# A two-layer decoder on one core: first tile on its own loads, mixture-of-experts rows finished in slot order

## The chip, the cores and the metric

The kernel runs on one core of a Trainium2 chip. A core has five engines with instruction queues of their own: TensorE (PE, matmuls; its weight loads are listed as PEld), VectorE (DVE), ScalarE (ACT), GpSimd (POOL) and SyncE (SP, here only the issuer of transfers). Every engine works through its own program in order and waits on semaphores for the others. The metric is the device time of one execution in microseconds (us); less is better.

## The reference

Two decoder layers over x of 2 x 512 tokens of width 256, with a context of 2 x 1024. Each sub-layer is followed by a LayerNorm of x plus the sub-layer's output:

```python
x = _layernorm(x + _L0_attn_ref(x, ...))          # attention between the 16 heads of one token
x = _layernorm(x + _L0_xattn_ref(x, ctx_1024, ...))
x = _layernorm(x + _L0_ffn_ref(x, ...))           # quantised gated FFN
x = _layernorm(x + _L1_attn_ref(x, ...))          # causal self-attention, 16 heads
x = _layernorm(x + _L1_xattn_ref(ctx_1024, x, ...))
x = _layernorm(x + _L1_ffn_ref(x, ...))           # mixture of experts
```

The first and the last sub-layer are what the change touches. The first begins with a projection with bias, `qkv = x @ W_qkv + b_qkv`. The last routes each of the N = 1024 tokens to one of E = 8 experts, and each expert keeps fewer than C = 128 of its tokens, in token order:

```python
logits = x @ Wr + br
probs = softmax(logits); gate = max(probs); idx = argmax(probs)
mask = one_hot(idx, E); pos = cumsum(mask, axis=0) * mask
mask = mask * (pos < C); gate = gate * sum(mask)
expert_in[e, c] = gate * x of the token with idx e and pos c
h = relu(expert_in @ W1[e] + b1[e]); eo = h @ W2[e] + b2[e]
out[n] = gate * eo[idx, pos]                      # zero for a token that was not kept
```

## The kernel before

Tokens lie in eight row tiles of 128 (one token per partition): X holds x row by row, xT holds it transposed. The program is written engine by engine, in queue order; nothing reorders it. The stages follow one another: the per-token attention over eight tiles (about 0 to 160 us of the span, VectorE in a long loop of products and sums over 4096 columns, lines 249, 1494 and 257), the cross-attention in two passes over the batches (to about 490), the FFN (to 610), the self-attention in two passes (to 755), the x-attention over eight tiles (to 828) and the mixture of experts.

**The start.** SP loads all of xT (1 MB), Wqkv (0.75 MB) and the two biases, broadcast to 96 partitions. TensorE, VectorE and ScalarE wait for all four loads (`stage_a`, 64). Tile 0 is multiplied with a bias row as a matmul of one row; for the other tiles VectorE splits the bias in three bf16 parts (lines 1433 to 1438) which enter through one matmul of 96 rows. SP issues the context's loads only when the four have landed.

**Clearing the slots.** After the FFN, SP stores a zero tile over `slot_in`, the DRAM buffer of 8 x 128 expert slots (line 539).

**The mixture of experts.** After the last x-attention tile, LayerNorm 4 is closed for rows 4 to 7 (moments, one power on GpSimd for the reciprocal root, line 1889, four normalisations, line 1466). TensorE transposes all rows, multiplies the router weights with xT in two halves (8 x 512), ScalarE adds the bias, TensorE turns the logits back, and VectorE routes all eight tiles at once (lines 1801 to 1829): maximum, one-hot, gate, and, after TensorE's count of earlier tokens, each token's slot. ScalarE multiplies the rows with the gate (line 1405); GpSimd scatters eight tiles of 128 rows to `slot_in` with indirect transfers (line 2052); SP loads them back in slot order in four parts (line 559). While this goes on TensorE runs 66 dummy matmuls (`busy`). Per expert: TensorE transposes 128 rows (line 1063), VectorE copies them, TensorE multiplies with W1, ScalarE applies relu and bias, TensorE multiplies with W2, VectorE adds b2 (line 1842) and SP stores the result to `slot_out`. When all eight are stored, GpSimd gathers the rows back in token order (line 2057), VectorE adds gate times row to X (line 1845), takes the moments (lines 1459 and 1460), and the last LayerNorm follows in two halves; SP stores the eight tiles.

Of the kernel before, what the change touches and what calls it, by code (L numbers as in the profile page):

```python
# [46 lines left out]
          "cos", "sin", "ident", "upper", "causal_neg", "slot_cols", "expert_ids"]  # L47


def build(nc, t, out):  # L50
    ctx = ExitStack()
    with ctx:
# [75 lines left out]
        bias = spare[0:BR, 3072:4096]  # L128
        bias_parts = [R4[0:BR, 2560 + 512 * k:3072 + 512 * k].bitcast(BF16) for k in range(3)]
# [26 lines left out]
        def scratch(name, n):  # L156
# [3 lines left out]
        slot_in = nc.dram_tensor("slot_in", (NE * CAP + T, D), F32, kind="Internal").ap()  # L160
        slot_out = nc.dram_tensor("slot_out", (NE * CAP, D), F32, kind="Internal").ap()
# [3 lines left out]
            "stage_a", "ctx", "qk0", "ropes", "consts", "ffn", "l1", "moe", "moe2", "misc", "masks", "xw", "xctx", "moe_w")}  # L165
# [3 lines left out]
        done = sem("out_stored")  # L169
# [136 lines left out]
        gx = R1[:, 0:2048].rearrange("p (t n) -> p t n", t=NT)  # L306
        rows = R1[:, 2048:4096].rearrange("p (e n) -> p e n", e=NE)
        eo = R1[:, 4096:6144].rearrange("p (e n) -> p e n", e=NE)
        moe = R4[:, 0:2048].rearrange("p (t n) -> p t n", t=NT)
# [8 lines left out]
        bcol = sb("bcol", [NE, 1])  # L318
# [3 lines left out]
        slot_to, slot_from = sb("slot_to", [P, NT], U32), sb("slot_from", [P, NT], U32)  # L322
        r = [sb(f"route{n}", [P, NT, NE]) for n in range(5)]
        ohot = r[0]
        rs = [sb(f"rs{n}", [P, NT, 1]) for n in range(6)]
# [4 lines left out]
        def mask_tile(eng, link, b, q):  # L330
# [9 lines left out]
            link(eng.tensor_tensor(dst, padv[b], dst, ALU.subtract))  # L340

# [74 lines left out]
        def _(sp):  # L416
# [117 lines left out]
            load(bcol[:], t["br"].unsqueeze(1), "moe")  # L534
# [31 lines left out]
            for i in range(NT):  # L566
                of_norm(sp, "normed", 5, i + 1)
                sp.dma_start(out.rearrange("(t p) n -> t p n", p=P)[i], X[:, i, :]).then_inc(done, 16)
# [1539 lines left out]
```

## Time and profile before

| | |
|---|---|
| device time, median of 3 runs | 897.58 us (892.23 to 900.55) |
| the profiled execution's own time | 898.71 us |
| its span, first to last instruction | 896.9 us |
| TensorE busy in the span | 774.1 us (86%) |
| VectorE busy | 679.4 us (76%) |
| ScalarE busy | 471.8 us (53%) |
| GpSimd busy | 255.3 us (28%) |

The rows below come from one profiled execution. A row of the timeline gives the start and the duration in us, engine, line, operation, output <- input, shape and how many instructions are merged in it; in brackets stands the idle time of that engine before it and what ended it. Busy time of TensorE is modelled at its ends, so a busy TensorE is not one at its peak. The column PEclk of the windows is the clock that TensorE was granted, 1.00 for 2.4 GHz and 0.50 for 1.2 GHz.

### The profile page before, as it was taken

Reading aid. Unit: us, or ns where it says so; the run is one execution under the profiler, and the core shown is the slowest. Engines: PE = TensorE matmul, PEld = TensorE weight load, DVE = VectorE, ACT = ScalarE, POOL = GpSimd, SP = SyncE. Lnnn points to the kernel's source line nnn. Section 1 sums busy time; section 2 is a strip of 40 time slices with the busy share of each in tenths; the row PEclk is TensorE's granted clock in tenths of the full one; section 3 lists DMA queues with packets and bytes.
Section 4 is the critical chain, followed back from the end, with each engine's and each line's share of the span. In section 5 each row is a group of like instructions: output and inputs, shape, how many; then the busy total and the mean of one; then the engine's idle time right before and its main releaser. Section 6 shows DMA issues by size and latency. Waiting matters only on the chain.

```text
span 896.9 us, 14074 instructions
## 1 busy us (share of the span) xinstructions
PE 774.1 (86%) x4556; PEld 514.1 (57%) x4556; DVE 679.4 (76%) x1304; ACT 471.8 (53%) x828; POOL 255.3 (28%) x235
## 2 busy tenths in 40 slices
PE   5687887768999998999998899998899898999880
PEld 2455664534565555555565545684577676567780
DVE  4989999568888889999886638964799997334225
ACT  0021111227887887888884457735699894322220
POOL 0615436252464580004400256500000100000304
PEclk9799999879999999999999999999999999999895
DMA  7301101441223224011101400025722110000333
GB/s 271 118 1 47 48 1 47 153 143 51 76 73 98 75 63 157 28 39 34 32 27 34 155 1 0 1 94 190 242 70 61 57 45 1 1 1 23 114 100 94
DMA packets 50900, 64.20 MB, mean 72 GB/s; under 512 B 4320, under 2 KB 42432, under 8 KB 50592
## 3 DMA queue, kind: packets, MB, share of 16 engines
q1 hardware_dynamic: 49792, 61.44, 21.1%
q0 software_dynamic: 768, 2.10, 0.8%
q8 instruction: 28, 0.46, 0.2%
q14 instruction: 24, 0.20, 0.1%
q10 hardware_dynamic: 288, 0.00, 0.0%
HBM read 40.46 MB, written 19.92 MB: 67 GB/s over the span
## 4 chain that ended last, share of the span: by engine, by line
PE 65%; DVE 19%; ACT 7%; issue 6%; DMA 2%; POOL 2%; SPq 0%; ACTq 0%; POOLq 0%; DVEq 0%
PE psum L575 42%; PE psum L789 17%; DVE R L249 4%; DVE R L257 4%; DVE R L1494 3%; PE psum L816 3%; ACT R L1099 3%; ACT R L1214 2%; ACT xT_s L1099 1%; POOL slot_in L2052 1%; PE psum L1009 1%; DMA R<-in_L_bout 1%; DVE R L1529 1%; PE psum L734 1%; DVE work L1524 1%
## 5 line engine op out<-in xcount | busy, mean ns | idle before, releaser
L1214 ACT ACTIVATE R<-R,negm 128x1024 f32<-128x1024 f32 (+4 forms) x256 | 211.8, 852 | 25.1 <-DVE negm L1566 12.6
L789 PE MATMUL psum<-ident_s,R 128*128 128x128 f32 x1344 | 191.8, 275 | 22.7 <-ACT R L1099 13.7
L789 PEld LDWEIGHTS psum<-ident_s,R 128*128 128x128 f32 x1344 | 153.6, 141 | 70.6 <-ACT R L1214 32.3
L1099 ACT ACTIVATE R<-psum 128x512 f32<-128x512 f32 (+3 forms) x273 | 140.8, 522 | 90.1 <-PE psum L575 45.2
L1579 DVE COPY R<-psum 128x512 f32<-128x512 f32 (+1 forms) x192 | 122.8, 639 | 3.4 <-PE psum L789 3.2
L575 PE MATMUL psum<-qks 96*128 96x512 bf16 (+3 forms) x384 | 115.2, 356 | 1.6 <-DVE negm L1569 0.9
L1986 POOL COPY vst<-R 128x128 f32<-128x128 f32 (+2 forms) x64 | 18.3, 288 | 287.8 <-PE psum L575 223.1
L1569 DVE CUSTOM_DVE_ANT_0 R<-psum,R 128x1024 f32<-128x1024 f32 x64 | 77.9, 1219 | 20.4 <-issue 11.5
L575 PE MATMUL psum<-R,vst 128*32 128x512 f32 (+3 forms) x896 | 92.0, 496 | 0.0
L575 PE MATMUL psum<-R,ident_s 128*128 128x256 f32 x256 | 63.5, 411 | 15.8 <-DVEq L1455 8.8
L575 PEld LDWEIGHTS psum<-R,ident_s 128*128 128x128 f32 x256 | 52.6, 208 | 26.6 <-DVE R L257 11.0
L1566 DVE CUSTOM_DVE_ANT_0 R<-psum,causal_s 128x128 f32<-128x128 f32 (+3 forms) x128 | 59.4, 484 | 7.9 <-issue 6.8
L575 PEld LDWEIGHTS psum<-qks 96*128 96x128 bf16 x384 | 32.3, 98 | 57.2 <-DVE negm L1569 51.7
L1166 ACT ACTIVATE R<-R 128x256 f32<-128x256 f32 x8 | 3.3, 417 | 101.9 <-DVE R L1499 101.9
L1889 POOL TENSOR_TENSOR rstd<-small 128x4 f32<-128x4 f32 x12 | 16.4, 1363 | 142.5 <-DVE small L1473 142.5
L1099 ACT ACTIVATE work<-psum 128x512 f32<-128x512 f32 x64 | 37.8, 591 | 31.6 <-PE psum L575 31.6
L575 PE MATMUL psum<-wqkv,xT_s 128*128 128x384 f32 (+1 forms) x96 | 36.7, 516 | 11.4 <-DMA R<-in_L_bout 9.0
L1569 DVE CUSTOM_DVE_ANT_0 R<-psum,cs 128x1024 f32<-128x1024 f32 x32 | 39.0, 1218 | 5.9 <-issue 5.8
L1569 DVE CUSTOM_DVE_ANT_0 R<-psum,xT_s 128x1024 f32<-128x1024 f32 x32 | 39.2, 1224 | 5.5 <-issue 3.0
L249 DVE TENSOR_TENSOR R<-R 128x4096 f32<-128x4096 f32 x8 | 39.1, 4884 | 4.7 <-ACT R L1099 4.5
L816 PE MATMUL psum<-ident_s,work 128*128 128x128 f32 x256 | 40.1, 279 | 0.1
L1652 DVE TENSOR_REDUCE small<-R 128x1 f32<-128x1024 f32 x24 | 29.3, 1220 | 12.4 <-ACT R L1099 11.8
(286 smaller groups left out, 1293.0 us busy)
## 6 DMA issues: line engine op xcount, KB each, us to landing
qks<-q_parts SPq DMA_DIRECT2D x64, 96.0 KB
qks<-k_parts SPq DMA_DIRECT2D x32, 192.0 KB
R<-in_W SPq DMA_DIRECT2D x2, 2048.0 KB, 8.3
qks<-k_parts SPq DMA_DIRECT2D x32, 96.0 KB
q_parts<-R SPq DMA_DIRECT2D x7, 384.0 KB, 2.6
R<-in_ctxT SPq DMA_DIRECT2D x1, 2048.0 KB, 9.3
R<-in_attn_mask SPq DMA_DIRECT2D x1, 2048.0 KB, 8.8
q_parts<-R SPq DMA_DIRECT2D x7, 256.0 KB, 3.0
```

The lines of the kernel that those rows point to most:

```text
L249: return eng.tensor_tensor(prodA.rearrange("p (h g d) -> p h g d", h=H, g=H)[:, h0:h1], q[:, h0:h1].unsqueeze(2).broadcast_to([P, n, H, HD ...
L257: return eng.tensor_tensor(prodB.rearrange("p (g h d) -> p g h d", g=H, h=H)[:, :, h0:h1], esc.rearrange("p (h g) -> p g h", h=H)[:, :, h0 ...
L575: return pe.matmul(o, l, r, start=a, stop=z, skip_group_check=True)
L789: m = pe.transpose(ps[bank][:, k * P:k * P + P], prob_of(p, j)[:, (k0 + k) * P:(k0 + k) * P + P], ident[:])
L816: m = pe.transpose(ps[7][:, q * P:q * P + P], otT[:, q * P:q * P + P], ident[:])
L1099: return act.activation(o, i, ACT.Copy)
L1214: act.activation(prob_of(p, j)[:, 0:w], tneg[j % 4][:, 0:w], ACT.Exp, bias=negm[:, j % 4:j % 4 + 1], scale=-1.0).then_inc(sg("exped"), 1)
L1494: link(dve.tensor_reduce(ssc, prodA.rearrange("p (n d) -> p n d", d=HD), AX, ALU.add))
L1566: m = dve.tensor_tensor_reduce(tneg[j % 4][:, 0:w], ps[b0][:, 0:w], mk, 1.0, HUGE, ALU.add, ALU.min, negm[:, j % 4:j % 4 + 1])
L1569: m = dve.tensor_tensor_reduce(tneg[j % 4], score_pair[j % 2], mk, 1.0, HUGE, ALU.add, ALU.min, negm[:, j % 4:j % 4 + 1])
L1579: dve.tensor_copy(pT[j // 4][:, k0:k0 + nk, (j % 4) * P:(j % 4) * P + P], ps[bank][:, 0:nk * P].rearrange("p (k q) -> p k q", k=nk))\
L1652: return dve.tensor_reduce(scl(c), src, AX, ALU.max, apply_absolute_value=True)
```

## The change

In the first stage SP loads only the first 128 columns of xT, Wqkv, one bias row for tile 0 and the bias in a 128 x 8 layout; the other columns of xT are a second load. VectorE splits the 128 x 8 bias in three parts, SP writes them to DRAM and reads them back as three rows of `bias_rows`, behind the loads of ctxT, WkT and WvT; tile 1 waits for these. TensorE runs 12 dummy calls before the wait for the first loads, and ScalarE one Exp.

The store that clears `slot_in` takes its data from a small tile that GpSimd fills after staging the last self-attention pass, and SP issues it after the last heads of that pass.

A row of `slot_in` now has 258 columns: the normalised token, its gate and its token number. Routing runs per half of the tokens; a token that is not kept gets an index outside `slot_in` and its scatter is dropped by the bounds check of the indirect transfer. All 1024 rows are also normalised as if no expert had added anything (`plain`) and stored by SP in two halves. ScalarE multiplies the loaded rows with their gates, and does the copies that VectorE did. VectorE forms token plus gate times b2 while the expert runs, adds gate times the expert's output, and takes moments and LayerNorm in slot order; GpSimd computes the reciprocal roots for two experts (for one at the end) between its indirect stores of finished rows to `out`, which drop empty slots. `slot_out`, the gathers and the eight output stores are gone.

The diff, cut to its core:

```diff
 SP
-            load(xT[:], kcv(t["xT"]), "stage_a")
+            load(xT[:, :, 0:P], kcv(t["xT"])[:, :, 0:P], "stage_a")
             load(wqkv0[:], kcv(t["L0_Wqkv"]), "stage_a")
-            load(bias[:, 0:3 * D], t["L0_bqkv"].unsqueeze(0).broadcast_to([BR, 3 * D]), "stage_a")
-            load(bias[:, 3 * D:4 * D], t["L0_bout"].unsqueeze(0).broadcast_to([BR, D]), "stage_a")
-
-            sp.wait_ge(loaded["stage_a"], 64)
+            load(first_bias, t["L0_bqkv"].unsqueeze(0), "stage_a")
+            load(bias_col[0:BR, :], t["L0_bqkv"].rearrange("(p n) -> p n", p=BR), "stage_a")
+            load(bias_col[BR:P, :], t["L0_bout"].rearrange("(p n) -> p n", p=P - BR), "stage_a")
+            load(xT[:, :, P:T], kcv(t["xT"])[:, :, P:T], "stage_b")
+            sp.wait_ge(sg("bias_split"), 1)
+            sp.dma_start(bias_split.rearrange("k (p n) -> p k n", p=P), bias_parts).then_inc(sg("bias_split"), 16)
+            sp.wait_ge(loaded["stage_b"], 16)
             load(ctxT, kcv(t["ctxT"]), "ctx")
             load(wkk, kcv(t["WkT"]), "ctx")
             load(wvv, kcv(t["WvT"]), "ctx")
+            sp.wait_ge(sg("bias_split"), 17)
+            for k in range(3):
+                load(bias_rows[32 * k:32 * k + 1, :], bias_split[k:k + 1, :], "stage_b")
...
-            sp.dma_start(slot_in[0:NE * CAP, :].rearrange("(e p) n -> p e n", p=P),
-                         causal[:, 0:D].unsqueeze(1).broadcast_to([P, NE, D])).then_inc(sg("slots_cleared"), 16)
...
             other_heads(sp, passes[3], q1_parts, k1_parts)
+            sp.wait_ge(sg("blank"), 1)
+            sp.dma_start(slot_in.rearrange("(e p) n -> p e n", p=P), blank[:].unsqueeze(1).broadcast_to([P, NE, ROW]))\
+                .then_inc(sg("slots_cleared"), 16)
...
-                sp.dma_start(slot_out[e * CAP:e * CAP + CAP, :], eo[:, e, :]).then_inc(sg("eo_stored"), 16)
...
+            for h in range(2):
+                sp.wait_ge(sg("plain_rows"), QT * h + QT)
+                sp.dma_start(out.rearrange("(t p) n -> p t n", p=P)[:, QT * h:QT * h + QT, :],
+                             plain[:, QT * h:QT * h + QT, :]).then_inc(sg("plain_stored"), 16)
 PE
-            pe.wait_ge(loaded["stage_a"], 64)
             pe.wait_ge(sg("consts_on_chip"), 1)
+            busy(12, 7)
+            pe.wait_ge(loaded["stage_a"], 80)
...
+                if i == 1:
+                    pe.wait_ge(loaded["stage_b"], 64)
...
+                for i in range(QT * h, QT * h + QT):
+                    of_norm(pe, "normed", 4, i + 1)
+                    for c in range(KC):
+                        m = pe.transpose(turned_row(i)[:, c * P:c * P + P], gx[:, i, c * P:c * P + P], ident[:])
+                    m.then_inc(sg("xT_turned"), 1)
+                for i in range(QT * h, QT * h + QT):
+                    of_norm(pe, "xT_copied", 4, i + 1)
+                    for c in range(KC):
+                        m = mm(ps[4][:, i * NE:i * NE + NE], xT[:, c, i * P:i * P + P], wr[:, c, :], c == 0, c == KC - 1)
                 m.then_inc(sg("logits"), 1)
...
+                busy(6, 2)
+
+                pe.wait_ge(sg("one_hot"), h + 1)
...
+                if h == 0:
+                    busy(2, 2)
...
-            busy(66, 5)
+            busy(40, 7)
 ACT
+            act.activation(small[:, 475:476], ones[:, 0:1], ACT.Exp)
...
+            def gate_rows(e):
+
+                act.wait_ge(sg(f"rows_in{e // 2}"), 16)
+                act.activation(gated[:, e, :], rows[:, e, 0:D], ACT.Copy, scale=rows[:, e, D:D + 1])\
+                    .then_inc(sg("rows_gated"), 1)
+
+            def rows_out(e):
+                act.wait_ge(sg("rows_turned"), e + 1)
+                copy(ein[:, :, e * P:e * P + P], ps[6 + e % 2][:, 0:D].rearrange("p (c n) -> p c n", c=KC))\
+                    .then_inc(sg("ein_copied"), 1)
...
             for e in range(NE):
+                if e + 2 < NE:
+                    rows_out(e + 2)
+                if e + 4 < NE:
+                    gate_rows(e + 4)
                 if e + 1 < NE:
                     relu(e + 1)
 DVE
+            ln_step(4, NT - 1, lambda: route(0))
+            place(0)
+            route(1)
+            place(1)
+
+            for i in range(NT):
+                moments(i, gx[:, i, 0:D])
...
+            for i in range(NT):
+                dve.wait_ge(sg("rstd_ready"), 2 * 5 + i // QT + 1)
+                TS(plain[:, i, :], gx[:, i, 0:D], mv[:, i, 0:1], rstd[:, i:i + 1], ALU.subtract, ALU.mult)\
+                    .then_inc(sg("plain_rows"), 1)
+
+            def with_bias(e):
...
+                link(dve.scalar_tensor_tensor(fin[:, e, :], b2s[e // 4][:, e % 4, :], rows[:, e, D:D + 1], rows[:, e, 0:D],
+                                              ALU.mult, ALU.add))
+
+            def combine(e):
+                dve.wait_ge(sg("eo_ready"), e + 1)
+                dve.scalar_tensor_tensor(fin[:, e, :], ps[2 + e % 2][:, 0:D], rows[:, e, D:D + 1], fin[:, e, :],
+                                         ALU.mult, ALU.add).then_inc(sg("combined"), 1)
+                dve.wait_ge(sg("combined"), e + 1)
+                moments(e, fin[:, e, :], mv_e[:, e, :])
+                TS(row_var[:, e:e + 1], mv_e[:, e, 1:2], LN_EPS, None, ALU.add).then_inc(sg("row_var"), 1)
+
+            def norm_row(e):
+
+                dve.wait_ge(sg("row_rstd"), e // 2 + 1 if e < 6 else e - 2)
+                TS(fin[:, e, :], fin[:, e, :], mv_e[:, e, 0:1], row_rstd[:, e:e + 1], ALU.subtract, ALU.mult)\
+                    .then_inc(sg("row_normed"), 1)
+
+            with_bias(0)
+            with_bias(1)
             for e in range(NE):
                 if e + 2 < NE:
+                    with_bias(e + 2)
+                combine(e)
+                if e in (2, 4, 6):
+                    norm_row(e - 2)
+                    norm_row(e - 1)
+            norm_row(6)
+            norm_row(7)
 POOL
             for i in range(NT):
+                pool.wait_ge(sg("slot_to"), i // QT + 1)
                 pool.indirect_dma_start(slot_in, bass.IndirectOffsetOnAxis(ap=slot_to[:, i:i + 1], axis=0),
+                                        gx[:, i, :], None, bounds_check=NE * CAP - 1, oob_is_err=False)\
+                    .then_inc(sg("scattered"), 16)
             rstd_of(5)
...
+            row_root(0, 2)
+            pool.wait_ge(sg("plain_stored"), 32)
+            store_rows(0)
+            row_root(2, 4)
+            store_rows(1)
+            store_rows(2)
+            row_root(4, 6)
+            store_rows(3)
+            row_root(6, 7)
+            store_rows(4)
+            row_root(7, 8)
+            store_rows(5)
+            store_rows(6)
+            store_rows(7)
```

## Rows read from the trace of the kernel before

**Rows 1.** The page's chain that ended last: shares of the span by engine

```profile
PE 65%; DVE 19%; ACT 7%; issue 6%; DMA 2%; POOL 2%; SPq 0%; ACTq 0%; POOLq 0%; DVEq 0%
```

**Rows 2.** Timeline of the first 46 us: first, second and third tile of qkv

```profile
9.05 2.93 PE L575 MATMUL psum<-wqkv,xT_s 128*128 128x384 f32 x4 [9.05 <-DMA R<-in_L_bout]
...
18.02 0.87 ACT L1099 ACTIVATE R<-psum 128x384 f32<-128x384 f32 x2 [6.76 <-PE psum L575]
...
18.92 4.42 DVE L249 TENSOR_TENSOR R<-R 128x4096 f32<-128x4096 f32 x1 [4.54 <-ACT R L1099]
...
31.32 4.93 POOL L1878 TENSOR_TENSOR work<-R,cs 128x512 f32<-128x512 f32 x1 [2.11 <-ACT R L1099]
...
35.16 5.37 DVE L249 TENSOR_TENSOR R<-R 128x4096 f32<-128x4096 f32 x1
...
41.73 1.27 POOL L1883 TENSOR_TENSOR work<-work,R 128x512 f32<-128x512 f32 x1
...
45.31 1.45 PE L575 MATMUL psum<-wqkv,xT_s 128*128 128x384 f32 x4
```

**Rows 3.** DMA issues: output<-input, queue, count, KB each, us from issue to landing

```profile
xT_s<-in_xT SPq DMA_DIRECT2D x1, 1024.0 KB, 5.0
...
slot_in<-causal_s SPq DMA_DIRECT2D x1, 1024.0 KB, 5.5
...
R<-in_WvT SPq DMA_DIRECT2D x1, 256.0 KB, 10.0
```

**Rows 4.** Windows: length, busy us of PE, PEld, DVE, ACT, POOL; PEclk, DMA, GB/s

```profile
0.00:3.00 3.00, 0.00 (x0) 0.00 (x0) 0.79 (x3) 0.00 (x0) 1.24 (x10) 1.00 0.35 61
3.00:6.00 3.00, 0.00 (x0) 0.00 (x0) 0.00 (x0) 0.00 (x0) 0.00 (x0) 1.00 1.00 409
752.00:754.00 2.00, 0.63 (x4) 0.42 (x4) 1.83 (x3) 0.20 (x1) 0.00 (x0) 1.00 0.00 0
756.00:758.00 2.00, 2.00 (x7) 1.53 (x7) 1.78 (x6) 0.38 (x1) 0.90 (x1) 0.50 0.00 0
840.00:850.00 10.00, 10.00 (x77) 10.00 (x76) 0.65 (x5) 2.73 (x7) 6.62 (x7) 0.82 0.23 79
```

**Rows 5.** Timeline of the tail, from the last x-attention tile's moments on

```profile
827.83 0.18 DVE L1460 BATCH_NORM_AGGREGATE mv<-stats 128x2 f32<-128x6 f32 x1
...
829.34 1.38 DVE L1466 TENSOR_SCALAR X<-X,mv,rstd 128x256 f32<-128x256 f32 x4 [1.12 <-POOL rstd L1889]
...
836.59 0.23 DVE L1806 TENSOR_TENSOR route<-route,rs 128x64 f32<-128x64 f32 x1
...
837.95 17.68 PE L575 MATMUL psum<-ones 128*128 128x128 f32 x132
...
840.50 0.17 DVE L1828 TENSOR_TENSOR slot_to<-rs 128x8 uint32<-128x8 f32 x1
...
841.55 1.24 POOL L2052 DMA_INDIRECT slot_in<-R,slot_to  x1 [12.25 <-ACT R L1405]
...
860.15 0.42 DVE L1842 TENSOR_TENSOR R<-psum,cs 128x256 f32<-128x256 f32 x1 [1.34 <-PE psum L575]
...
872.66 0.42 DVE L1842 TENSOR_TENSOR R<-psum,cs 128x256 f32<-128x256 f32 x1 [0.44 <-PE psum L575]
...
875.58 0.99 POOL L2057 DMA_INDIRECT R<-slot_out,slot_from  x1 [23.93 <-DMA slot_out<-R]
...
879.67 0.48 DVE L1845 SCALAR_TENSOR_TENSOR X<-R,rs,X 128x256 f32<-128x256 f32 x1 [6.59 <-DMA R<-slot_out,slot_from]
...
881.39 0.43 DVE L1459 BATCH_NORM_STATS2 stats<-X 128x6 f32<-128x256 f32 x1
...
885.41 1.17 POOL L1889 TENSOR_TENSOR rstd<-small 128x4 f32<-128x4 f32 x1
```

**Rows 6.** The chain in order of time: start, us, what; scatters and rows load

```profile
850.69 2.42 DMA slot_in<-R,slot_to
...
853.13 2.85 DMA R<-slot_in
```

More of the change, by code:

```diff
@@ L127, in build @@
         BR = 96
-        bias = spare[0:BR, 3072:4096]
-        bias_parts = [R4[0:BR, 2560 + 512 * k:3072 + 512 * k].bitcast(BF16) for k in range(3)]
+        first_bias = R3[0:1, 0:3 * D]
+        bias_col, bias_left = R4[:, 6656:6664], R4[:, 6664:6672]
+        bias_parts = R4[:, 6672:6684].bitcast(BF16).rearrange("p (k n) -> p k n", k=3)
         bias_rows = R4[0:BR, 6144:6656].bitcast(BF16)
@@ L321, in build @@
         eid = sb("eid", [P, NE])
[L322 to L325, printed above, removed]
+        slot_to, token = sb("slot_to", [P, NT], U32), sb("token", [P, NE], U32)
+        lg, sub, ex, tmp = [sb(f"route{n}", [P, NT, NE]) for n in range(4)]
+        nlmax, esum, first, pos, slot = [sb(f"rs{n}", [P, NT, 1]) for n in range(5)]
+        blank = sb("blank", [P, ROW])
+        mv_e, row_var, row_rstd = sb("mv_e", [P, NE, 2]), sb("row_var", [P, NE]), sb("row_rstd", [P, NE])
         mv = sb("mv", [P, NT, 2])
@@ L1392, in _ @@
                 copy(xpT[:, i % 2, 0:4, :], ps[4][:].rearrange("p (k q) -> p k q", k=4)).then_inc(sg("x_pT0"), 1)
-            xT_out(4)
-            act.wait_ge(loaded["moe"], 16 * 5)
             for h in range(2):
-                act.wait_ge(sg("logits"), h + 1)
-                act.activation(work[h][0:NE, :], ps[2 + h][0:NE, :], ACT.Identity, bias=bcol[:])\
-                    .then_inc(sg("logits_copied"), 1)
-            act.wait_ge(sg("route_sub"), 1)
-            act.activation(r[2][:], r[1][:], ACT.Exp).then_inc(sg("route_exp"), 1)
-            act.wait_ge(sg("gated"), 1)
-            for i in range(NT):
-                act.activation(gx[:, i, :], X[:, i, :], ACT.Copy, scale=rs[1][:, i, :]).then_inc(sg("gated_rows"), 1)
+                for i in range(QT * h, QT * h + QT):
+                    of_norm(act, "xT_turned", 4, i + 1)
+                    copy(xT[:, :, i * P:i * P + P], turned_row(i).rearrange("p (c n) -> p c n", c=KC))\
+                        .then_inc(sg("xT_copied"), 1)
+                half_t = slice(QT * h, QT * h + QT)
+                act.wait_ge(sg("route_sub"), h + 1)
+                act.activation(ex[:, half_t, :], sub[:, half_t, :], ACT.Exp).then_inc(sg("route_exp"), 1)
+            def gate_rows(e):
[6 more added lines that the diff above has]
+                    .then_inc(sg("ein_copied"), 1)
             def relu(e):
@@ L1843, in _ @@
-            for i in range(NT):
-                dve.wait_ge(sg(f"rows_back{i // 2}"), 32)
-                link(dve.scalar_tensor_tensor(X[:, i, :], moe[:, i, :], gate[:, i, :], X[:, i, :],
-                                              ALU.mult, ALU.add))
-                moments(i)
-                ln_step(5, i)
+                    with_bias(e + 2)
[4 more added lines that the diff above has]
+            norm_row(6)
```

198 lines of the change are left out of this document (93 added, 105 removed).

## The prediction

> **What bounds the kernel now.** I read the page's chain first, then the timeline of both ends of the span, then the landings of the transfers. The chain runs over TensorE for 65% of the span and VectorE for 19% [rows 1]; between 19 and 826 us it is matmuls and vector work that the change leaves alone. It touches two stretches where the chain is made of waits. At the start nothing computes until 9.05 us, when the last of four first loads lands; then TensorE takes 8.95 us for the first tile, ScalarE 0.87 for two copies, and VectorE's first product starts at 18.92 [rows 2]. At the end, after the last x-attention tile's moments (828.0), come routing to 840.67, eight scatters by GpSimd, one round trip through DRAM into the experts (853.11 to 855.98), the experts, a second round trip with eight gathers, the last LayerNorm and the store [rows 5, 6]. That tail is 68.9 of 896.9 us and nearly all serial. The sum below is made against the profiled execution's own time, 898.71 us (span 896.9 and 1.8 around it), which is 1.1 over the median of the runs, 897.58.
>
> **Start.** The wait now covers 128 of 1024 columns of xT, Wqkv and three small loads: 0.13 + 0.79 MB instead of 2.2. The first 3 us moved 61 GB/s, the next 409 [rows 4]: 0.92 MB are through at 3 + (0.92 - 0.18)/0.409 = 4.8 us. The 1.05 MB of xT were so by 5.1 and landed 0.6 later, at 5.7 (5.0 after issue) [rows 3]. So 5.4, and 0.4 more for small loads issued last: 5.8 (bounds 5.4, and 9.05 if they wait out everything).
>
> TensorE meanwhile runs 12 dummy matmuls from 1.05. The 128x384 matmuls of the first tile took 0.73 each (2.93 for four), those of the third 0.36 [rows 2]: half and full level, 1.2 and 2.4 GHz, whatever the clock column says of the first 20 us. The 132 dummies of the tail give the rise: mean clock 0.82 over 840 to 850 means 3.6 us of it at half, so it rose at 843.6, after 5.7 us of dummies [rows 4, 5]. At 0.227 us each at half (132 in 17.68 us, 5.7 of them at half), 12 calls of two are 5.4 us: until 6.5, the rise near 6.7. The first tile then starts at 6.4 (5.8 if an early rise ends the dummies sooner), takes 4.5 us at full level (8.95/2; 4.0 to 5.4 with a late rise), copies 0.9: product at about 11.4 (10.7 to 12.6) against 18.92. **Gain 7.5.**
>
> What is late next: tile 2's matmuls wait for three bias rows that now go through DRAM and are issued behind ctxT, WkT and WvT. WvT, issued within a microsecond of 9.05, took 10.0 us [rows 3] and landed near 20; with xT's rest landing near 8.1 instead of 9.05 (0.38 MB less ahead) the rows come at about 19.5. TensorE needs up to 6.3 us for tile 2 at half level (twice 2.93 and two small bias matmuls), ScalarE 0.9: 26.7. VectorE wants it at 35.16 - 7.5 = 27.7 [rows 2]. I cost it at nothing with 1 us to spare; the far bound is the whole 7.5. The bias split on VectorE (four 8-column operations instead of nine wide ones) and the early table load of ScalarE hide behind the loads.
>
> **Clearing the slots.** The 1 MB store (5.5 us) [rows 3] moves from behind the FFN to behind the last head loads of self-attention. Before, the chain ran over matmuls beside it; after, transfers are idle there and the scatters come 85 us later. The two memsets on GpSimd fall into its wait for the last tile. Nothing either way; without that cover 5.5.
>
> **Routing, in halves.** The eighth tile is ready at 828.0 as before. The first half's logits are sixteen small matmuls behind four copies: about 829.5 (828.9 if only the last copy and its matmuls count, 829.8 at the dummies' rate for all). Seven operations on 32 columns (0.23 for 64, 0.17 for 8 [rows 5]) give the one-hot at 831.1, two more 831.5; only then come four row norms (1.38), so the second half is 2.2 us later than before. Five operations place the first half: 833.95. From slot index to scatter took 0.88 (840.67 to 841.55) [rows 5], so scatters start at 834.8 instead of 841.55. The second half's index is ready near 838, under the first four scatters (to 840.0): hidden, by 2 us. All eight take what they took (841.55 to 850.69, 1.31 apart), the last lands 2.42 later [rows 6]: 846.4. GpSimd's two roots for the plain rows and two 0.5 MB stores come behind; the first row store wants them near 860, some 5 us after they should be down; a store later than that costs its lateness. The rows load takes 2.85 [rows 6]: 849.2 against 855.98. **Gain 6.7.**
>
> **Experts.** Before, the first result came 4.1 us after the rows (860.15) and then one each 1.79 us [rows 5]. The new gating and copies on ScalarE (two more per expert, 0.4 each by the 0.87 for two [rows 2]) stay under that pace; they add 0.2 to the first. But the 40 dummies (9.1 us at full level) end near 846, and TensorE idles 3 us. After the 1.3 us gap in 752 to 754 the clock read 0.50 at 756 to 758 [rows 4]; I take half level for the first expert, 2.5 us more (bounds 0 and 4.1): first result at 856.0.
>
> VectorE now does per expert: bias sum 0.48, combine 0.48, moments 0.43 + 0.18, variance 0.17, norm 0.35 (1.38/4), with issue gaps 2.3 us [rows 5]. It, and GpSimd behind it, set the pace. Expert 5's variance comes after six combines with moments (6 x 1.38), five bias sums with two index copies (3.0) and four norms (1.4): 12.7 us after the first result. Behind it on GpSimd's queue stand three roots (1.1 each, by the 1.17 for four columns) and five row stores 1.26 to 1.31 apart, the last landing 2.42 after its start: 3.3 + 7.5. A two-column root has no row: between a quarter of that and 1.17, I take the top. So the end is 856.0 + 23.6 = 879.6 instead of 896.9. **Tail gain 17.3**, the 6.7 among it: store, second round trip and late norm (24 us from 872.66) become a paced stage with a short end.
>
> **The sum.** 898.71 - 7.5 - 17.3 = 873.9, say 874.
>
> **A rule against it.** GpSimd's multiplication took 4.93 us beside VectorE's wide two-input product and its addition of the same shape 1.27 beside a reduction [rows 2]. The gathers however took 0.99 and the root 1.17 in the stretch of L1845, which has two inputs in SBUF (0.48) [rows 5]. The Trainium skill, GPSIMD Engine Reference, section 1 (Specifications), says that GpSimd's SBUF interface is shared with VectorE and contends with instructions that have two SBUF inputs; the first pair of rows agrees, the gathers do not show it. By that rule the eight bias sums could each hold a store or a root up.
>
> **Rivals.** (a) Half the first gain: the clock rises only after the first tile. 8.95 us from 6.4, product at 16.3: 7.5 shrinks to 2.6, 879. For it: the first tile itself ran 8.95 us without a rise; against: the dummies are full-height, the bias matmuls were one row. (b) Tile 2 waits for its bias rows: up to 7.5 lost, 876 to 881. For it: 1 us of margin on a landing that queues behind 2.5 MB. (c) GpSimd is held off by two-input vector work: at most one 0.48 instruction at each of thirteen steps, of which eight stand at the end: 4 to 6 us, 878 to 880. (d) Everything starts warm: experts at full level and GpSimd the only pace (eight stores and five roots from 3.4 us after the first result, end at 20.5): 853.5 + 20.5 = 874.0, total 868. (e) **Slower**: the indirect transfers now check each index against a bound and drop those outside; no row shows one. Sixteen stand in the tail in line. At the 0.99 of a gather each costs nothing new [rows 5]; from 1.55 us more apiece the whole gain is gone, from 2.1 more (about 3.1 each) the kernel is over 1% slower, 907 and up. The far bound is the 4.93 of a wide GpSimd operation. [...] Below that point it is a smaller loss: 0.5 more is 8 us, 882.
>
> **How the numbers follow.** Forecast 0.52 (869 to 879, its own bounds); (a) 0.09; (b) 0.12; (c) 0.06; (d) 0.09; (e) small, 878 to 889, 0.08; (e) large, slower, 0.03; two rivals together near 888 to 900, 0.01. The range 866 to 884 holds the forecast, (a) to (d) and part of small (e), less the scatter of runs (892 to 901 before): about 8 in 10. About 1%, 9 us, is what can be told from no change. Faster by more than that: all but large (e), part of small (e) and the last: 0.93; within: 0.04; slower 0.03.
>
> **What would show it.** First product near 11.4 us, 128x384 matmuls at 0.36 in the first tile; no VectorE wait for ScalarE before the second product; scatters starting 6.7 us earlier against the eighth tile's moments, at 1.26 apart; the last scatter to the first expert's transposes under 4 us; results 2.3 us apart with VectorE full, GpSimd's row stores back to back at the end. Wrong if scatters are wider apart, if bias rows land past 21 us, or if TensorE stays at half level through the experts.

## The result and the profile after

| | before | after |
|---|---|---|
| device time, median | 899.07 us (892.23 to 900.63) | 874.02 us (871.78 to 876.12) |
| ratio of the times, 95% interval | | 0.9735 (0.9697 to 0.9772) |
| the profiled execution's own time | 898.71 us | 871.78 us |
| its span | 896.9 us | 869.7 us |

The kernel is about 25 us faster, as forecast (874, range 866 to 884). The two profiled executions differ by 26.9 us, and the stages below are read from them.

The start: first the timeline of TensorE, then that of VectorE and ScalarE.

```profile
1.04 5.04 PE L586 MATMUL psum<-ones 128*128 128x128 f32 x24 [1.04 <-DVE ones L1461]
6.08 1.56 PE L586 MATMUL psum<-wqkv,xT_s 128*128 128x384 f32 x4
...
19.90 2.90 PE L586 MATMUL psum<-wqkv,xT_s 128*128 128x384 f32 x4 [9.10 <-DMA R<-bias_split]
```

```profile
11.74 4.42 DVE L251 TENSOR_TENSOR R<-R 128x4096 f32<-128x4096 f32 x1 [4.82 <-ACT R L1115]
...
26.03 0.87 ACT L1115 ACTIVATE R<-psum 128x384 f32<-128x384 f32 x2 [4.05 <-PE psum L586]
...
27.22 6.01 DVE L251 TENSOR_TENSOR R<-R 128x4096 f32<-128x4096 f32 x1
```

Four matmuls of the first tile take 1.56 us where they took 2.93 [rows 2]: the matmuls on ones ahead of them brought the full level (`no_dummies` below). The first product starts at 11.74 and not at 18.92. The second has no idle time in front of it, but ScalarE's copies end at 26.90, only 0.3 us ahead of its start.

The tail: VectorE's timeline, then GpSimd's.

```profile
819.55 0.18 DVE L1490 BATCH_NORM_AGGREGATE mv<-stats 128x2 f32<-128x6 f32 x1
...
822.37 0.19 DVE L1825 TENSOR_TENSOR keyok<-eid,rs 128x32 bf16<-128x32 f32 x1
...
825.18 0.16 DVE L1840 SCALAR_TENSOR_TENSOR slot_to<-rs 128x4 uint32<-128x4 f32 x1
...
829.58 0.16 DVE L1840 SCALAR_TENSOR_TENSOR slot_to<-rs 128x4 uint32<-128x4 f32 x1
...
846.80 0.48 DVE L1883 SCALAR_TENSOR_TENSOR R<-psum,R 128x256 f32<-128x256 f32 x1 [4.26 <-PE psum L586]
848.78 0.48 DVE L1883 SCALAR_TENSOR_TENSOR R<-psum,R 128x256 f32<-128x256 f32 x1 [0.23 <-PE psum L586]
...
858.79 0.15 DVE L1887 TENSOR_SCALAR row_var<-mv_e 128x1 f32<-128x1 f32 x1
...
860.77 0.48 DVE L1883 SCALAR_TENSOR_TENSOR R<-psum,R 128x256 f32<-128x256 f32 x1
...
863.48 0.41 DVE L1892 TENSOR_SCALAR R<-R,mv_e,row_rstd 128x256 f32<-128x256 f32 x1 [1.05 <-POOL row_rstd L2118]
```

```profile
826.33 1.24 POOL L2110 DMA_INDIRECT slot_in<-R,slot_to  x1 [5.30 <-DVE slot_to L1840]
827.87 0.98 POOL L2110 DMA_INDIRECT slot_in<-R,slot_to  x1 [0.30 <-issue]
...
853.35 1.05 POOL L2123 DMA_INDIRECT out<-R,token  x1 [2.45 <-DVE R L1892]
854.63 0.72 POOL L2118 TENSOR_TENSOR row_rstd<-row_var,small 128x2 f32<-128x2 f32 x1 [0.23 <-DVE row_var L1887]
855.55 1.04 POOL L2123 DMA_INDIRECT out<-R,token  x1 [0.20 <-issue]
857.64 0.97 POOL L2123 DMA_INDIRECT out<-R,token  x1 [1.05 <-DVE R L1892]
859.03 0.72 POOL L2118 TENSOR_TENSOR row_rstd<-row_var,small 128x2 f32<-128x2 f32 x1 [0.43 <-DVE row_var L1887]
...
862.86 0.58 POOL L2118 TENSOR_TENSOR row_rstd<-row_var,small 128x1 f32<-128x1 f32 x1
863.63 1.17 POOL L2123 DMA_INDIRECT out<-R,token  x1 [0.19 <-issue]
865.11 0.98 POOL L2123 DMA_INDIRECT out<-R,token  x1 [0.30 <-issue]
866.39 0.97 POOL L2123 DMA_INDIRECT out<-R,token  x1 [0.30 <-issue]
```

And the chain between them, the lines that answer to [rows 6]:

```profile
835.53 2.19 DMA slot_in<-R,slot_to
...
837.74 2.84 DMA R<-slot_in
```

The last x-attention tile's moments stand at 819.55 against 827.83 [rows 5], so 8.28 us were gained by then. From those moments to the first scatter it is now 6.8 us and not 13.7; the rows are back at 840.58; the end is 50.2 us behind the moments and not 69.1. The tail therefore gave 18.9 us. By the time the rows are back 7.1 of them are gained; the other 11.8 come behind, where the last result stands 3.5 us further from the rows than before (20.2 against 16.7), but the end only 8.9 us behind the last result and not 24.2.

### The profile page after: what moved, and what is told of

Same layout as the page of the kernel before. It is cut to its first block, busy times and chain, and to the rows that moved or that the text cites. A ratio compares the mean times of both kernels' runs of the same rounds, so it can differ in the third digit from the quotient of the medians.

```text
span 869.7 us, 14164 instructions
## 1 busy us (share of the span) xinstructions
PE 768.0 (88%) x4576; PEld 514.2 (59%) x4576; DVE 681.7 (78%) x1336; ACT 473.4 (54%) x836; POOL 260.3 (30%) x242
## 4 chain that ended last, share of the span: by engine, by line
PE 65%; DVE 21%; ACT 7%; issue 5%; POOL 2%; DMA 1%; POOLq 0%; ACTq 0%; DVEq 0%
PE psum L586 42%; PE psum L802 17%; DVE R L251 4%; DVE R L1524 4%; DVE R L259 4%; PE psum L829 3%; ACT R L1115 3%; ACT R L1232 2%; PE psum L1022 1%; ACT xT_s L1115 1%; DVE R L1559 1%; DVE stats L1489 1%; POOL slot_in L2110 1%; DVE work L1554 1%; PE psum L747 1%
## 5 line engine op out<-in xcount | busy, mean ns | idle before, releaser
L1232 ACT ACTIVATE R<-R,negm 128x1024 f32<-128x1024 f32 (+4 forms) x256 | 211.9, 852 | 25.8 <-DVE negm L1596 12.5
L802 PE MATMUL psum<-ident_s,R 128*128 128x128 f32 x1344 | 192.0, 275 | 22.7 <-ACT R L1115 13.7
L1115 ACT ACTIVATE R<-psum 128x512 f32<-128x512 f32 (+3 forms) x281 | 144.2, 518 | 101.4 <-PE psum L586 53.5
L2042 POOL COPY vst<-R 128x128 f32<-128x128 f32 (+2 forms) x64 | 18.3, 288 | 288.0 <-PE psum L586 223.2
L586 PE MATMUL psum<-R,ident_s 128*128 128x256 f32 x256 | 58.7, 389 | 8.2 <-DVEq L1485 8.0
L586 PEld LDWEIGHTS psum<-R,ident_s 128*128 128x128 f32 x256 | 49.4, 195 | 17.2 <-DVE R L259 9.9
L586 PE MATMUL psum<-wqkv,xT_s 128*128 128x384 f32 (+1 forms) x96 | 34.0, 486 | 10.5 <-DMA R<-bias_split 9.1
L1682 DVE TENSOR_REDUCE small<-R 128x1 f32<-128x1024 f32 x24 | 29.3, 1220 | 12.4 <-ACT R L1115 11.8
```

The lines of the kernel that those rows point to most:

```text
L586: return pe.matmul(o, l, r, start=a, stop=z, skip_group_check=True)
L802: m = pe.transpose(ps[bank][:, k * P:k * P + P], prob_of(p, j)[:, (k0 + k) * P:(k0 + k) * P + P], ident[:])
L1115: return act.activation(o, i, ACT.Copy)
L1232: act.activation(prob_of(p, j)[:, 0:w], tneg[j % 4][:, 0:w], ACT.Exp, bias=negm[:, j % 4:j % 4 + 1], scale=-1.0).then_inc(sg("exped"), 1)
L1682: return dve.tensor_reduce(scl(c), src, AX, ALU.max, apply_absolute_value=True)
```

## The experiments

Each kernel was timed beside runs of the kernel before on the same chip. One kernel's runs spread by 2 to 9 us, so effects below 2 us are read inside a stage of the trace, from one event to another, and the medians stand beside them.

### Each half alone

`start_alone` is the kernel before with the new lines of the first stage (the core of them here); `tail_alone` is the changed kernel with those lines undone:

```diff
-            load(xT[:], kcv(t["xT"]), "stage_a")
+            load(xT[:, :, 0:P], kcv(t["xT"])[:, :, 0:P], "stage_a")
...
+            busy(12, 7)
+            pe.wait_ge(loaded["stage_a"], 80)
```

> The kernel before with only the new start (first columns of xT in a load of their own, a one-row bias for tile 1, the split of the biases over 128 partitions and through memory, 24 matmuls on ones ahead of the first tile); the routing, the clear of the slots and the end are those of before. Theory: the start is worth what the two traces show at the moments of the last x tile, 827.83 against 819.55 = 8.28 us, and nothing of it is given back behind, so 899.1 - 8.3 = 890.8 us. Rival: part of it is lost in the old routing and end (a colder TensorE, a transfer that lands no earlier): 893 us or more.

> The changed kernel with the old start; the late clear from the tile on chip, the scatters half by half, the experts finished in slot order and the roots between the row stores stay. Theory: the parts add up. The traces give the tail 27.2 - 8.3 = 18.9 us: 899.1 - 18.9 = 880.2 us, and the sum of the two gains alone equals that of both, 25 to 27 us. Rival: the tail needs the early start to find its transfers done, and alone gains under 17 us: 882 or more.

`start_alone` took 892.93 us against 898.80, ratio 0.9924 (0.9898 to 0.9951); `tail_alone` 880.23, ratio 0.9780 (0.9739 to 0.9820). The product of the two ratios is 0.9706, the change's own 0.9735: they add up within their intervals. From the start of the last x tile's statistics (the operation ahead of its moments) to the end `tail_alone` takes 51.3 us against 69.5, a gain of 18.2, so the tail does not need the early start.

The start alone brought 5.9 us where 8.3 were expected. The interval of its ratio reaches from 4.4 to 9.2 us, so the totals alone show no shortfall; the trace shows one: the last x tile's statistics came 7.9 us earlier, but the last store of the experts' results only 6.6 (866.52 against 873.11). Here are three windows of the kernel before, then two of `start_alone`, with the columns of [rows 4], and two rows of TensorE's timeline in `start_alone`.

```profile
836.00:840.00 4.00, 2.35 (x17) 2.36 (x18) 3.26 (x17) 0.82 (x3) 0.00 (x0) 0.60 0.00 0
840.00:844.00 4.00, 4.00 (x23) 4.00 (x22) 0.65 (x5) 2.73 (x7) 2.15 (x2) 0.55 0.09 33
844.00:848.00 4.00, 4.00 (x39) 4.00 (x38) 0.00 (x0) 0.00 (x0) 2.94 (x4) 1.00 0.30 102
```

```profile
832.00:836.00 4.00, 4.00 (x38) 4.00 (x37) 0.71 (x5) 2.79 (x7) 2.09 (x2) 1.00 0.11 37
...
848.00:852.00 4.00, 3.70 (x19) 3.46 (x18) 1.18 (x3) 0.73 (x2) 0.00 (x0) 0.61 0.38 126
```

```profile
829.92 14.98 PE L583 MATMUL psum<-ones 128*128 128x128 f32 x132
847.80 0.66 PE L1073 MATMUL psum<-ident_s,R 128*128 128x128 f32 x4 [2.90 <-DMA R<-slot_in]
```

In the kernel before, the matmuls on ones began at the half level (0.60, 0.55) and so happened to last until the rows came (17.68 us for the 132) [rows 5]. In `start_alone` they ran at the full level (14.98 us), ended 2.9 us before the rows, and the first expert ran at a granted 0.61. A cover made of a fixed number of instructions is shorter when it runs faster. `start_warm` is `start_alone` with a longer one, 78 calls of two matmuls in place of 66 (the 66 of the text ahead are calls, not matmuls):

```diff
-            busy(66, 5)
+            busy(78, 5)
```

> The kernel with only the new start, and 156 instead of 132 matmuls on ones behind the routing's counts (13 steps of 2 at 0.115 us cover the 2.9 us in which TensorE had no work ahead of the rows). Theory: the new start alone brought the rows 8.23 us earlier but the last store of the experts' results only 6.6 us, since the matmuls on ones ran at the full level this time, were done 2.9 us before the rows, and the first expert fell to the half level (granted 0.86 and 0.71); with more of them the experts take again 17.1 us from the rows to the last store's start and not 18.8: 891.3 on the same count as 892.9. Rival: the 1.6 us come from elsewhere (the transfers, VectorE): 18.8 us as without them.

From the first expert's transposes to the last result's store it took 17.03 us (18.72 in `start_alone`, 17.09 in the kernel before): the level was the cause. The total, 893.62 us, shows nothing of it, since the last of the added matmuls now ended about 1 us behind the rows, which leaves a gain of 0.6 us, far below the spread of the runs.

### The start

`no_dummies`:

```diff
-            busy(12, 7)
             pe.wait_ge(loaded["stage_a"], 80)
```

> The changed kernel without the 24 matmuls on ones ahead of the first tile. Theory: they do nothing but bring TensorE to its full level by the time the first tile's columns land; without them its 12 matmuls take what they took in the kernel before, 8.95 us and not 4.73, the first product starts at about 16.0 and not 11.74, and nothing behind takes it up: +4.2 us, 878.2. Rival: the level rises inside the tile, or tile 2's wait for the bias rows makes good for it: under 2 us.

It took 876.46 us. TensorE's timeline of this kernel, and VectorE's first product:

```profile
6.71 2.90 PE L586 MATMUL psum<-wqkv,xT_s 128*128 128x384 f32 x4 [6.71 <-DMA R<-in_L_bout]
9.54 1.14 PE L586 MATMUL psum<-R,ones 1*128 1x384 f32 x2
10.62 1.56 PE L586 MATMUL psum<-wqkv,xT_s 128*128 128x384 f32 x4
```

```profile
13.95 4.43 DVE L251 TENSOR_TENSOR R<-R 128x4096 f32<-128x4096 f32 x1 [6.49 <-ACT R L1114]
```

The first half of the tile ran at the half level and the second at the full one: the product came 2.2 us later, not 4.2, and 0.6 of that is a later landing (6.71 against 6.08 at the latest). So the rival's mechanism, a rise inside the tile, is what happened, at a little over its 2 us; my theory had the size wrong. When the level rises without the dummies is not constant: in the kernel before the whole tile stayed at half [rows 2]; in `tail_alone`, with the same start, the first four matmuls of the second tile already took 1.56 us (2.92 before). With the dummies the first tile ran at the full level and the first product started between 11.65 and 12.48 in all ten profiles that have them. They buy 1.6 us against this run, up to 4.2 against a first tile that stays at half as in the kernel before, and they make the first tile the same each time.

`late_bias` issues the same three loads two lines further down:

```diff
-            for k in range(3):
-                load(bias_rows[32 * k:32 * k + 1, :], bias_split[k:k + 1, :], "stage_b")
             load(X[:], t["x"].rearrange("(t p) n -> p t n", p=P), "misc")
             load(wout0[:], kcv(t["L0_Wout"]), "misc")
+            for k in range(3):
+                load(bias_rows[32 * k:32 * k + 1, :], bias_split[k:k + 1, :], "stage_b")
```

> The changed kernel with the three loads of the split bias rows issued behind those of X and Wout, not ahead of them. Theory: tile 2's copies (done 26.90) have 0.3 us to spare against the second product (27.22); X and Wout together took SP 3.7 us to issue, so the rows are issued at about 15.5 and land at about 22.7 and not 19.9, tile 2 is done at about 29.7, and the second product and all behind it come 2.5 us later: 876.5. Rival: the order of the loads is hidden as before: 874.0.

The timeline: TensorE waits for the rows until 23.39, 3.5 us longer, and VectorE now waits 2.51 us for tile 2.

```profile
23.39 2.90 PE L586 MATMUL psum<-wqkv,xT_s 128*128 128x384 f32 x4 [12.41 <-DMA R<-bias_split]
...
29.89 4.42 DVE L251 TENSOR_TENSOR R<-R 128x4096 f32<-128x4096 f32 x1 [2.51 <-ACT R L1115]
...
31.38 4.07 POOL L1934 TENSOR_TENSOR work<-R,cs 128x512 f32<-128x512 f32 x1 [2.25 <-ACT R L1115]
```

The second product starts 2.67 us late, as expected. It ends only 1.1 us late (34.31 against 33.23), because GpSimd's conversion is over by then and the product takes 4.42 us and not 6.01 (see the last section). At the statistics of the first attention's seventh tile the delay is 2.28 (158.42 against 156.14). The median, 874.60 us, moved by 0.6 only; with a spread of 4 us the two do not contradict each other, and what the order is worth at the end stays open. That the wait appears is shown: the margin that I had put at 1 us was 0.3 in the profile of the changed kernel, and 0.3 to 2.5 in the nine profiles that have this start with the dummies and these loads in their place, since the rows land at different moments (19.07 to 20.51) and the level rises at different points of tile 2.

### Routing and the clear

`whole_route`:

```diff
-                pool.wait_ge(sg("slot_to"), i // QT + 1)
+                pool.wait_ge(sg("slot_to"), 2)
```

> The changed kernel in which GpSimd waits for the second half's slots before the first scatter. Theory: the scatters stand 1.27 us apart on GpSimd from the first to the last, so their start sets when the rows are back: first scatter at 829.7 + 0.9 = 830.5 and not 826.33, +4.2 us at the landing of the rows, and another 0 to 1 us in the first expert since TensorE stands still longer ahead of it: 878.2 to 879. Rival: the landing of the last transfer or the load of the rows sets it, and starting half earlier bought under 2 us: 876 or less.

```profile
832.44 1.24 POOL L2110 DMA_INDIRECT slot_in<-R,slot_to  x1 [9.53 <-DVE slot_to L1840]
```

It took 878.11 us, 4.1 more. From the last x tile's statistics (820.98 here) to the first scatter it was 11.46 us against 7.24, to the rows' return 25.55 against 21.49. From the second on the scatters stand 1.27 us apart either way; what the halves buy is an earlier first scatter, and all of it arrives at the rows.

`clear_early` issues the clear where it stood before (at 603.67 here and at 733.87 in the changed kernel), from the new tile, which GpSimd fills at its start:

```diff
             load(eid[:], t["expert_ids"].unsqueeze(0).broadcast_to([P, NE]), "moe2")
+            sp.wait_ge(sg("blank"), 1)
+            sp.dma_start(slot_in.rearrange("(e p) n -> p e n", p=P), blank[:].unsqueeze(1).broadcast_to([P, NE, ROW]))\
+                .then_inc(sg("slots_cleared"), 16)
```

> The changed kernel with the clear of the slots where it stood in the kernel before (early, behind the loads), from the same tile on chip, filled by GpSimd at its start. Theory: the place of the clear is worth nothing: it is done long before the first scatter either way, and the loads beside it have time to spare: 874.0, first scatter at the same distance from the second half's... last x tile's moments (6.6 us). Rival: early it takes DMA time from the start's loads, or late it takes it from the self-attention: 1 us or more either way.

It took 873.79 us, and the first scatter started 7.23 us behind the statistics (7.24). The place of the clear is worth nothing that can be measured.

### The experts and the end

`more_dummies`:

```diff
-            busy(40, 7)
+            busy(55, 7)
```

> The changed kernel with 110 matmuls on ones in place of 80 ahead of the experts, so that TensorE is active until the gated rows come (840.7 at 0.115 us each and two to a pass, where it stopped at 837.7). Theory: TensorE's half level in the first expert (transposes, hidden layer and outputs of about 841.2 to 845.1) comes from the 3.6 us without work ahead of it; then the first expert's result comes about 2.0 us earlier (4.2 us behind the rows as in the kernel before, not 6.2), and since nothing but TensorE paces the experts up to the fifth, the end comes 1.5 to 2 us earlier: about 872.3. Rival: GpSimd, which has eight stores and five roots to issue, sets the end: the first result is earlier, the last store is not: 874.0.

The windows of the changed kernel and, below, of `more_dummies`, with its group of the eight results (count, shortest, median and longest, first and last start):

```profile
836.00:840.00 4.00, 1.66 (x15) 1.47 (x14) 2.38 (x8) 0.00 (x0) 2.70 (x3) 1.00 0.32 79
840.00:844.00 4.00, 2.77 (x12) 2.31 (x13) 2.09 (x6) 2.72 (x7) 0.00 (x0) 0.71 1.00 314
844.00:848.00 4.00, 4.00 (x27) 3.82 (x27) 1.09 (x4) 2.90 (x9) 0.00 (x0) 0.86 0.42 146
```

```profile
836.00:840.00 4.00, 4.00 (x38) 4.00 (x37) 2.07 (x7) 0.00 (x0) 3.01 (x3) 1.00 0.27 70
840.00:844.00 4.00, 3.77 (x30) 3.14 (x30) 2.40 (x7) 2.95 (x9) 0.00 (x0) 1.00 0.93 263
...
L1883 DVE SCALAR_TENSOR_TENSOR R<-psum,R x8: 475/484/485, 845.6 to 859.6; 128x256 f32<-128x256 f32 x8
```

With TensorE active up to the rows the clock stays at 1.00. The first result follows the rows by 4.8 us and not by 6.2; the distance from it to the last store is unchanged (19.62 and 19.59), so the 1.4 us reach the end. The median is 873.13; the rest of the 2 us I had put on it was the gating on ScalarE, which the new path keeps ahead of the first transposes.

`one_behind`, VectorE first and then GpSimd:

```diff
-                if e in (2, 4, 6):
-                    norm_row(e - 2)
+                if e >= 1:
                     norm_row(e - 1)
-            norm_row(6)
             norm_row(7)
...
-            row_root(0, 2)
+            row_root(0, 1)
             pool.wait_ge(sg("plain_stored"), 32)
-            store_rows(0)
-            row_root(2, 4)
...
+            for e in range(1, NE):
+                row_root(e, e + 1)
+                store_rows(e - 1)
             store_rows(7)
```

> The changed kernel with one root per expert instead of pairs, each expert's rows normed behind the combine of the next one and stored behind its root (root 0, root 1, store 0, root 2, store 1, ...). Theory: the end is set by GpSimd, whose last five stores and two roots follow one another without a wait from 859.96 on because the stores of the first experts are late (store 0 starts 6.5 us behind the first result, held by the pair of roots and by the norm that stands behind the third combine). One behind, store 0 starts about 4 us behind the first result, and behind the last variance (862.1) stand only root 7, store 6 and store 7: last store at about 864.3 instead of 866.4, 2 us less: 872.0. Rival: eight roots of 0.58 to 0.6 us with 0.2 us ahead of each cost GpSimd more than five, 8 x 0.8 against 5 x 0.85, and eat it: 874 or more.

GpSimd's timeline of this kernel:

```profile
849.27 1.04 POOL L2121 DMA_INDIRECT out<-R,token  x1 [0.45 <-issue]
850.49 0.66 POOL L2116 TENSOR_TENSOR row_rstd<-row_var,small 128x1 f32<-128x1 f32 x1 [0.18 <-DVE row_var L1887]
851.54 1.04 POOL L2121 DMA_INDIRECT out<-R,token  x1 [0.38 <-issue]
...
863.04 0.97 POOL L2121 DMA_INDIRECT out<-R,token  x1 [0.30 <-issue]
```

The first store starts 4.5 us behind the first result (844.77) and not 6.6, the last one 18.3 and not 19.6: 1.3 us gained of 2. The rival took the rest: a root, a store and the gaps cost 2.1 us per expert, so from the first store on GpSimd has hardly a wait. The median is 874.60, its runs from 868.43 to 874.92; the gain is shown in the trace and not by the median.

`no_plain`:

```diff
-            for i in range(NT):
-                moments(i, gx[:, i, 0:D])
...
-                sp.dma_start(out.rearrange("(t p) n -> p t n", p=P)[:, QT * h:QT * h + QT, :],
-                             plain[:, QT * h:QT * h + QT, :]).then_inc(sg("plain_stored"), 16)
```

> The changed kernel without the plain rows: the moments, roots, norms and the two stores of the tokens that no expert keeps are left out, so that those rows of the result are not written. Theory: all of it is hidden behind the scatters and the load of the slots (it ended at 840.7 on the queue and at 840.3 on VectorE, when the rows came at 840.58): 874.0, and the distance from the rows to the last store stays 25.8 us. Rival: GpSimd's two roots of 2.19 us, issued right behind the last scatter, or the two 512 KB stores delay the rows or the first row store: 1 us or more less.

It took 873.78 us. From the rows to the last store it was 25.7 us against 25.8. Work for 1024 rows, two roots and 1 MB of stores hide wholly behind the scatters, the round trip and the first expert.

`best` has the edits of `more_dummies` and `one_behind`:

```diff
-            busy(40, 7)
+            busy(55, 7)
...
-            row_root(0, 2)
+            row_root(0, 1)
```

> The changed kernel with both edits at its end: 110 in place of 80 matmuls on ones ahead of the experts, and one root per expert with each expert's rows normed and stored one behind. Theory: the two add up, since one moves the first result and the other the distance from the first result to the last store: alone they gave 6.22 - 4.77 = 1.45 us (rows back to first result) and 19.59 - 18.24 = 1.35 us (first result to last store); together 23.0 us from the rows to the last store in place of 25.8, 2.8 us less, 871.2. Rival: GpSimd's 2.1 us per expert (a root, a store and the gaps) was hidden by the slow first expert and now sets all eight, so that only one of the two counts: 872.6.

It took 869.62 us (867.95 to 872.80), ratio to the kernel before 0.9699 (0.9661 to 0.9737). Rows (839.51) to first result 4.8 us, first result to last store 18.3, together 23.1 against 25.8, as the sum had it: the two add up. It is the fastest kernel of the study; that it beats the changed kernel, 0.9735 (0.9697 to 0.9772), is shown by the stage and not by the intervals of the totals, which overlap.

## Why the prediction held, step by step

The tail's predicted moments are on the clock of the kernel before; the measured ones are shifted by the 8.28 us that the moments had gained.

| step | predicted | measured |
|---|---|---|
| first loads landed | 5.8 | 6.1 |
| dummies ahead of the first tile, 24 matmuls | 5.4 us | 5.04 us |
| first tile, 12 matmuls | 4.5 us | 4.73 us |
| first product | 11.4 (gain 7.5) | 11.74 (7.18) |
| bias rows landed | 19.5 | 19.9 |
| tile 2 in place, spare time | 26.7, 1.0 us | 26.9, 0.3 us |
| one-hot of the first half | 831.1 | 830.65 |
| first scatter | 834.8 | 834.6 |
| scatters apart, mean | 1.31 | 1.31 (1.27 from the second on) |
| second half's index | near 838 | 838.0 |
| rows back | 849.2 (gain 6.7) | 848.9 (7.1) |
| rows to first result | 6.8 us | 6.2 us |
| first result to end | 23.6 us | 22.9 us |
| tail gain | 17.3 | 18.9 |

**Start.** Right in mechanism: smaller loads, full level in the first tile, tile 2 hidden. The level rose a little sooner than the 6.7 us that I had worked out: the tile's first matmuls, from 6.08 on, already ran at the full one. (One matmul at half comes out of [rows 4, 5] at 0.225 us and not 0.227; the 5.4 us stay.) The gain grew from 7.2 us at the first product to 7.9 at the start of the second and 8.3 at the last x tile, in work that the change leaves alone. The first step has a name: before, a 128x256 product of VectorE took 1.18 us beside GpSimd's conversion of the padding mask, and now, standing earlier, 0.42. The second has none; it is within the spread described below (in the nine profiles with this start and these loads the last x tile's statistics stand between 816.97 and 822.03), so 8.3 is the figure of one pair of executions. The term with the least room came out as rival (b) feared, but on the right side of the edge: 0.3 us left in this execution, and `late_bias` shows that the edge is real.

**Routing.** Each step within half a microsecond. `whole_route` shows the mechanism: let the scatters wait for the second half, and 4.1 us are lost. Nothing was paid for the bounds check: an indirect transfer with it took 0.97 to 0.98 us on GpSimd, one without 0.96 (before). Rival (e) falls with that. Of the 7.1 us gained when the rows are back, `whole_route` isolates 4.1; the other 3.0 (the shorter way to the logits and to the slots), like the 11.8 behind the rows, are read from the traces of the two kernels and isolated by no run.

**Experts.** The half level ahead of the first expert was predicted and was there; `more_dummies` takes it away and 1.4 us with it, where I had put 2.5.

**The end.** The order of steps was right and two of its sizes were wrong. VectorE did set the pace: the second result is the last that it waited for (0.23 us <- PE), and from there it has no idle time until 862.44, where it waits for the last root. But it was faster than I had it: the results came 2.0 us apart on average and not 2.3 (1.98 with no norm between, 2.43 with two, 1.27 and 1.90 for the last two, which have no bias sum ahead of them), and expert 5's variance ended 12.1 us behind the first result (858.94), where I had 12.7. GpSimd waited 0.43 us for it and then ran three roots and five stores without a wait, as predicted. From that variance to the end it took the 10.8 us of the forecast, but by terms that cancelled: the roots, put at 1.1 us each for want of a row, took 0.72, 0.59 and 0.58, 1.4 less in all; the stores and the gaps around them took 0.4 more; and the stretch behind the last store's start took 3.3 us (866.39 to 869.7), not 2.42. That five stores stand behind expert 5's variance, as the forecast counted, comes from the pairing: store 0 waits for the norms behind the third combine, 6.6 us behind the first result. `one_behind` puts that at 1.3 us.

**The rivals.** (a) The clock had risen by the end of the dummies, in all ten profiles that have them. (b) Not taken, by 0.3 us. (c) What it feared did not happen to any size that counts: the store beside VectorE's last norm took 1.17 us and those behind a root 1.04, where others took 0.97; a few tenths over the whole end. (d) Half of it, the warm start of the experts, was not there; made by hand, it brought 1.4 us.

**The total.** That the forecast of 874 met the median of 874.02 so closely is luck. The start and the tail together are 2.4 us off (0.8 at the start, counted at the last moments, and 1.6 in the tail), both on the fast side, and against the profiled execution (871.78) the forecast was 2.1 us high. The median is 2.2 us above that execution; that is the spread between runs.

## What to carry to other kernels

A dummy cover should be sized by the event that it has to reach and by the level at which it will run; whatever moves the event or the level shortens or lengthens it, and the cost turns up in the next stage. Where a queue alternates between small computations and transfer issues, count its gaps and see whether the first issue can start earlier: one root behind one store did better than pairs, although it issues three more roots. And here the serial tail paid nearly in full for each microsecond by which its first transfer started earlier (4.2 us at the first scatter, 4.1 at the rows), while the plain rows and the clear, for which nothing waits, cost nothing that could be measured.

## What the runs showed of the hardware

**An exclusive port.** GpSimd's rows of the changed kernel beside VectorE's second product (27.22 to 33.23, above):

```profile
27.07 1.89 POOL L1954 TENSOR_SCALAR keyok<-R 128x2048 bf16<-128x2048 uint8 x1 [25.00 <-DMA R<-in_key_pad]
29.04 5.32 POOL L1934 TENSOR_TENSOR work<-R,cs 128x512 f32<-128x512 f32 x1
34.44 1.27 POOL L1936 TENSOR_TENSOR R<-R,cs 128x512 f32<-128x512 f32 x1
```

GpSimd's conversion began first, and VectorE's product took 6.01 us where it takes 4.42 alone: 1.6 more, about the time until the conversion ended. Then GpSimd's product of 1.27 us took 5.32; 4.2 of them lie before the end of VectorE's. In `late_bias` VectorE began first and took 4.42, and the same GpSimd product took 4.07, until 1.1 us behind it. In `best` VectorE's second product began 0.04 us ahead of the same conversion, and the two changed places:

```profile
27.77 4.42 DVE L251 TENSOR_TENSOR R<-R 128x4096 f32<-128x4096 f32 x1
...
27.81 6.14 POOL L1952 TENSOR_SCALAR keyok<-R 128x2048 bf16<-128x2048 uint8 x1 [25.74 <-DMA R<-in_key_pad]
```

In these four meetings whoever started first ran at its own speed and the other waited it out. The Trainium skill, SBUF — State Buffer, section "SBUF: two separate sides", states this as an exclusive lock that is held for a whole instruction, where VectorE has two inputs in SBUF and GpSimd reads SBUF; the trace agrees: 6.01 us for VectorE's product where GpSimd was first, 5.32 and 6.14 for GpSimd's instructions where VectorE was. My prediction had named the sharing but not that the order decides who pays, nor that the earlier second product would meet the conversion: by its end the start's gain is 7.3 us (33.23 against 40.53) and not the 7.9 of its start.

**When the level rises.** On identical instructions, TensorE's first tile ran wholly at half in the kernel before (its last two one-row matmuls took 1.64 us), in `tail_alone` the level rose at its end (1.08 us for those two), and in `no_dummies` it rose inside the tile. What decides it stays open.

**A spread of some microseconds.** Profiles of kernels that are the same up to the tail differ there: the statistics of the first attention's first tile stood at 45.41 (after), 45.51 (`one_behind`) and 45.72 (`no_plain`), those of the last x-attention tile at 819.09, 816.97 and 822.03. Most of the difference arises in the attention stages and the FFN between 160 and 740 us. Which instructions vary was not followed up; it is why the totals could not settle effects of 1 to 2 us and the stages had to.
